# A chunked state-space mixer with a routed gate: an earlier state copy, and a sum of squares split between two engines

## The edit

Three things. In chunk 0 VectorE copies the new state (`S`) right behind its product for y; before, it did so behind two taps and `x_times_dt`. GpSimd adds the upper two of the four channel groups of `ysq` onto the lower two, at the end of its chunk's work, and VectorE's sum reads two groups and no longer four. And VectorE's sum for a chunk stands no longer at the end of that chunk but in the next one, behind `over_rms` and the product `yo` and ahead of the first tap and of y; that of the last chunk stands ahead of the last two `over_rms`. TensorE's and ScalarE's programs stay as they are.

```diff
--- before.py
+++ after.py
@@ -199,6 +199,7 @@
         pads_written, seq0_loaded = sem("pads_written"), sem("seq0_loaded")
         corrected, bank4_open, seeded = sem("corrected"), sem("bank4_open"), sem("seeded")
         ssq_done, half_ready, fin_gated = sem("ssq_done"), sem("half_ready"), sem("fin_gated")
+        ysq_halved = sem("ysq_halved")
         ea_loaded = [sem(f"ea_loaded{b}") for b in range(2)]
         const_ready, pstep = sem("const_ready"), sem("pool_setup_step")
         wtr_done, wtr_evac = sem("wtr_done"), sem("wtr_evac")
@@ -559,6 +560,8 @@
                         products(s + 1, 0)
                     if not (first and c == 0):
                         root(n - 1, (c - 1) % CPS)
+                    pool.wait_ge(sq_done, n + 1)
+                    pool.tensor_tensor(ysq[:, 0:2 * P], ysq[:, 0:2 * P], ysq[:, 2 * P:4 * P], ALU.add).then_inc(ysq_halved, 1)
                     if more and c > 1:
                         gather(s + 1, 1 - b, ((0, 1), (2, 3))[c - 2], None if first else 4 * s)
 
@@ -1085,10 +1088,10 @@
 
             def channel_sums(n, c):
 
-                dve.wait_ge(sq_done, n + 1)
+                dve.wait_ge(ysq_halved, n + 1)
                 if not (isinstance(n, int) and n < 2):
                     dve.wait_ge(ssq_done, n - 1)
-                nc.vector.tensor_reduce(ysh[:, c % 2, :], ysq[:, :].rearrange("p (k t) -> p t k", t=P), AX.X, ALU.add).then_inc(half_ready, 1)
+                nc.vector.tensor_reduce(ysh[:, c % 2, :], ysq[:, 0:2 * P].rearrange("p (k t) -> p t k", t=P), AX.X, ALU.add).then_inc(half_ready, 1)
 
             def over_rms(n, c):
 
@@ -1113,6 +1116,8 @@
                     if c > 0:
                         dve.wait_ge(yoff_done, 3 * s + c)
                         nc.vector.tensor_tensor(yo[:, :, :], k4(bank[5][:, :]), eab[:, b, :, tok], ALU.mult).then_inc(yo_ready, 1)
+                    if not first_chunk(first, c):
+                        channel_sums(n - 1, (c - 1) % CPS)
                     if conv_now:
                         conv(s + 1, 1 - b, 2 * c, (1,))
                     dve.wait_ge(yd_done, n + 1)
@@ -1125,20 +1130,18 @@
                         if not first:
                             dve.wait_ge(gated, n)
                         nc.vector.tensor_tensor(y[:, c, :, :], k4(bank[4][:, :]), sz[:, b, :, tok], ALU.mult).then_inc(gated, 1)
+                        dve.wait_ge(snew_done, 3 * s + 1)
+                        nc.vector.tensor_copy(S[:, :], bank[5][:, :]).then_inc(S_ready, 1)
                     if conv_now:
                         conv(s + 1, 1 - b, 2 * c, (2,))
                     if c < CPS - 1 or more:
                         x_times_dt(n + 1, (c + 1) % CPS)
                     if conv_now:
                         conv(s + 1, 1 - b, 2 * c, (3,))
-                    if c < CPS - 1:
-
+                    if c in (1, 2):
                         dve.wait_ge(snew_done, 3 * s + c + 1)
-                        if c == 0:
-                            nc.vector.tensor_copy(S[:, :], bank[5][:, :]).then_inc(S_ready, 1)
-                        else:
-                            dve.wait_ge(Sd_ready, 2 * s + c)
-                            nc.vector.tensor_tensor(S[:, :], bank[5][:, :], Sd[:, :], ALU.add).then_inc(S_ready, 1)
+                        dve.wait_ge(Sd_ready, 2 * s + c)
+                        nc.vector.tensor_tensor(S[:, :], bank[5][:, :], Sd[:, :], ALU.add).then_inc(S_ready, 1)
                     if c < CPS - 1 or more:
                         masked(n + 1, (c + 1) % CPS)
                         B_by_token(n + 1)
@@ -1148,13 +1151,13 @@
                             head_tokens(s + 1, 1 - b, 0, ZT)
                         if c == 2:
                             head_tokens(s + 1, 1 - b, ZT, XT)
-                    channel_sums(n, c)
 
             main(0, 0, True, True)
             with dve.Fori(0, SEQS // 2 - 1) as p:
                 main(2 * p + 1, 1, False, True)
                 main(2 * p + 2, 0, False, True)
             main(SEQS - 1, 1, False, False)
+            channel_sums(NCH - 1, CPS - 1)
             over_rms(NCH - 2, CPS - 2)
             over_rms(NCH - 1, CPS - 1)
 
```

## The program it belongs to

```python
x  = L0_attn_x                                  # (16, 512, 256)
xn = _layernorm(x)
# mixer, on xn (normalised again, with norm_w and norm_b)
zxbcdt = xn2 @ in_proj_w.T                      # z 512 | xBC 768 | dt 8
xBC = silu(conv4(xBC) + conv_b)                 # causal, 4 taps, by channel
...
Y_diag = einsum(C, B, L, X)                     # inside a chunk
Y_off  = einsum(C, state before the chunk, exp(a_cum))
y = Y_diag + Y_off + D * xs
y = y * silu(z)
y = y * rsqrt(mean(y**2, -1) + EPS) * rms_w     # the sum of squares over 512 channels
s = xn + y @ out_proj_w.T
# gate: each token takes one of 8 experts
g = silu(expert[idx(token)](xn))
out = x + s * g
```

## Baseline

| | before |
|---|---|
| median of three runs | 850.69 us |
| the profiled execution, its own time | 850.32 us |
| its span in the profile | 848.2 us |
| mean granted TensorE clock, share of full speed | 0.979 |
| TensorE matmul (PE) busy | 725.5 us, 86% |
| VectorE (DVE) busy | 671.5 us, 79% |
| ScalarE (ACT) busy | 592.5 us, 70% |
| GpSimd (POOL) busy | 489.9 us, 58% |
| PE on the chain that ended last | 50% |
| DVE on that chain | 16% |

### One profiled run, no edit

The page is one execution under the profiler, slowest core; times in us unless marked ns, Lnnn a source line. Parts: engine busy times, 40 slices in busy tenths (PEclk is TensorE's granted clock), DMA queues, the critical chain, the costliest instruction groups (busy, mean ns, idle before and its releaser), DMA issues.

```text
span 848.2 us, 17017 instructions
## 1 busy us (share of the span) xinstructions
PE 725.5 (86%) x5002; PEld 514.8 (61%) x5002; DVE 671.5 (79%) x1291; ACT 592.5 (70%) x1130; POOL 489.9 (58%) x615
## 2 busy tenths in 40 slices
PE   5574466599989999999999999999999999999973
PEld 3574432487956576566657666666656656665752
DVE  4999877643478989798988889798898979888871
ACT  5686633465677786968777686967778696777760
POOL 7387777665554654645565464645555464556563
PEclk9999997699999999999999999999999999999997
DMA  6876472698850142331404142240514234140410
GB/s 188 312 262 216 176 254 99 189 298 269 260 145 13 39 121 63 98 101 51 137 15 139 54 110 70 82 127 25 139 40 122 60 94 116 37 140 17 112 38 25
DMA packets 70475, 102.88 MB, mean 121 GB/s; under 512 B 11129, under 2 KB 51393, under 8 KB 70433
## 3 DMA queue, kind: packets, MB, share of 16 engines
q1 hardware_dynamic: 58801, 73.28, 29.6%
q0 software_dynamic: 10528, 28.27, 10.1%
q10 hardware_dynamic: 1104, 0.79, 0.3%
HBM read 64.94 MB, written 37.36 MB: 121 GB/s over the span
## 4 chain that ended last, share of the span: by engine, by line
PE 50%; DVE 16%; ACT 10%; issue 9%; POOL 8%; DMA 5%; SPq 1%; DVEq 0%; ACTq 0%; POOLq 0%
PE bank L1394 11%; PE bank L1260 8%; PE bank L1255 7%; DVE xc L988 6%; POOL sorted_scratch L446 5%; PE bank L1415 4%; PE bank L1408 4%; PE bank L1333 3%; DMA ffn_x<-sorted_scratch 2%; PE bank L1322 2%; PE bank L1433 2%; ACT sz L656 2%; ACT Em L704 2%; PE bankL L1322 2%; PE bank L1302 2%
## 5 line engine op out<-in xcount | busy, mean ns | idle before, releaser
L988 DVE SCALAR_TENSOR_TENSOR xc<-bank,conv_w_scaled,xc 128x511 f32<-128x511 f32 (+2 forms) x288 | 213.9, 743 | 26.5 <-ACT xc L636 22.9
L546 POOL TENSOR_TENSOR y<-y,sz 128x512 f32<-128x512 f32 x48 | 61.3, 1276 | 166.9 <-DVE y L1121 166.8
L1255 PE MATMUL bank<-xT,w_in 128*128 128x512 f16 x576 | 142.4, 384 | 5.7 <-DVE xc L988 3.2
L1394 PE MATMUL bank<-w_out,y 128*128 128x256 f32 x512 | 124.3, 386 | 7.2 <-DVE BT L1044 3.9
L708 ACT ACTIVATE xsT<-bank 128x512 f32<-128x512 f32 x64 | 38.0, 594 | 109.5 <-PE bank L1333 109.5
L1394 PEld LDWEIGHTS bank<-w_out,y 128*128 128x128 f32 x512 | 94.6, 190 | 25.0 <-issue 6.7
L1260 PE MATMUL bank<-xT,w_in 128*128 128x512 f16 x372 | 90.7, 380 | 22.2 <-DVE S L1138 21.0
L1255 PEld LDWEIGHTS bank<-xT,w_in 128*128 128x128 f16 x576 | 56.9, 104 | 59.3 <-issue 7.8
L636 ACT ACTIVATE xc<-bank,conv_bias_all,conv_w_scaled 128x512 f32<-128x512 f32 x96 | 74.2, 774 | 22.7 <-PE bank L1255 21.9
L1039 DVE SCALAR_TENSOR_TENSOR Em<-Em,bank 128x1024 f32<-128x1024 f32 x64 | 77.4, 1210 | 5.7 <-ACT Em L704 5.7
L722 ACT ACTIVATE bank<-xc,D_by_channel 128x128 f32<-128x128 f32 x256 | 79.2, 366 | 0.0
(11 more groups left out here) (234 smaller groups left out, 1668.3 us busy)
## 6 DMA issues: line engine op xcount, KB each, us to landing
ea_by_channel<-ea_scratch SPq DMA_DIRECT2D x30, 512.0 KB, 8.0
ffn_x<-sorted_scratch SPq DMA_DIRECT2D x72, 128.0 KB, 3.7
gate_scratch<-ffn_gate POOLq DMA_DIRECT2D x72, 128.0 KB, 4.0
xT_scratch<-xTs SPq DMA_DIRECT2D x16, 512.0 KB, 3.5
xT<-xT_scratch SPq DMA_DIRECT2D x16, 512.0 KB, 9.9
out<-ob SPq DMA_DIRECT2D x16, 512.0 KB, 10.6
xg<-in_L_attn_x SPq DMA_DIRECT2D x15, 512.0 KB, 5.1
xin<-in_L_attn_x SPq DMA_DIRECT2D x15, 512.0 KB, 3.5
```

The source lines that it names most:

```text
L988: nc.vector.scalar_tensor_tensor(xc[:, b, u, tap:], bank[u % 2][:, 0:SEQ - tap], cws[:, u, TAPS - 1 - tap:TAPS - tap], xc[:, b, u, tap:], ...
L1255: last = mm(bank[u % 2][:, :], wz[:, w, k, DI + u * P:DI + (u + 1) * P], xT[:, b, a, k, :], start=(i == 0), stop=(i == 3 * KT - 1))
L1394: last = mm(bank[3][:, 2 * P:], y[:, c, k, :], wo[:, k, :], start=(k == 0), stop=(k == ZT - 1))
```

## A guess before measuring

The prediction took TensorE, with almost no idle time in the main loop, and VectorE, nearly as full, to bound the kernel. Its terms: 850.7 - 9 + 1.3 = 843 us, range 834 to 851 us.

## On the chip

Change in run time: -1.2%.

| | before | changed |
|---|---|---|
| median of four runs each | 851.47 us (848.12 to 854.17) | 839.65 us (839.35 to 843.38) |
| ratio | | 0.9877, 95% interval 0.9849 to 0.9905 |
| profiled execution, its own time | 850.32 us | 839.35 us |
| its span | 848.2 us | 837.2 us |
| VectorE busy | 671.5 us | 633.2 us |

What follows compares the result with a forecast made beforehand.

Steps and rivals of the forecast that it cites:

- The main cause: Chunk 0: TensorE's z_in waits 1.50 us per sequence for the state copy; copying right behind y closes this gap.
- a gain of TensorE lasts only as far as VectorE keeps up: Main loop: TensorE has almost no idle time, VectorE is nearly as full, so VectorE limits what a TensorE gain brings.
- VectorE's taps are bounded by ScalarE: Chunk 0: VectorE's three taps wait for ScalarE and end at 588.50 us as before; yo moves from 590.03 to about 589.0 us.
- The strongest rival: ScalarE's taps absorb chunk 0's gain; the sum delays the state 0.5 us in chunks 1 and 2: 865 us; slower by over 1%: 0.07.
- The gain per sequence: Main loop: 0.6 us gained per sequence, times 15, 9 us in all.
- the shortened sum: VectorE's sum ahead of y: half the elements, an estimated 0.5 us, giving back half of what yo gains.
- 0.1 us was forecast for chunk 3: Chunk 3: the sum leaves the path to over_rms, 0.1 us more gained.
- the late place of the sum: Chunk 2: the later sum costs VectorE 0.5 us, but TensorE has about that much slack at the state.
- the 0.58 us: Chunk 1: TensorE already waits 0.58 us for the state sum, which would come about 0.5 us earlier, not 1.5.
- The first sequence: No cost was forecast here: GpSimd's addition, about 0.73 us, fits its idle time save at the end of the program.
- The end of the program: VectorE's last sum waits for GpSimd's addition ahead of an over_rms on the path: about 1.3 us lost.
- GpSimd's load in the middle: GpSimd's addition, about 0.73 us, fits into its idle time, save at the end of the program.

## Afterwards

### Why the prediction was right, and where its terms were off

The prediction was 843 us: some 9 us gained in the loop, by closing a wait of TensorE as far as VectorE lets it through, and 1.3 us lost at the end of the program. The median was 839.65 us, the ratio 0.9877. The mechanism of the gain was the one forecast; the sizes were off on both sides.

**The main cause.** TensorE's matmuls for the next sequence (`z_in`) waited 1.50 us per sequence for VectorE's state copy in chunk 0. The early copy closes that wait. But VectorE's product `yo` of chunk 1 stands behind taps that wait for ScalarE and behind the whole sum of 1.03 us, so with the copy moved alone VectorE's next state sum came 12.46 us behind y of chunk 0, where it had come 12.65 us behind it, and TensorE waited 0.95 us there. With the sum shortened too, to 0.42 us, it came 11.83 us behind. Neither part does it alone. With the copy moved alone a middle sequence took 37.43 us, with GpSimd's addition alone 37.44 us, against 37.63 us before; with both it took 36.58 us, and 36.59 us with the sum in its old place. 0.2 and 0.2 us apart make 1.05 us together. The step of the prediction that a gain of TensorE lasts only as far as VectorE keeps up was right. The Trainium skill, page "Perfetto Trace Analysis", section "Optimization Strategies", advises to optimize the engines that block the critical path while the matmul engine idles; by that rule the trace agrees for the pair, and it shows that here two such steps were needed to get the matmuls going.

**VectorE's taps are bounded by ScalarE: right.** The prediction said that VectorE's convolution taps of chunk 0 would end when they did, as they wait for ScalarE, and that the product `yo` of chunk 1 would move up from 8.88 to about 7.8 us behind y of chunk 0. It moved to 7.74 us. The taps waited 0.58 us for ScalarE after the change and 0.59 us before it. The strongest rival, that the taps would absorb the whole gain of chunk 0 and the sum ahead of y then delay the state, falls with this: the state sum of chunk 1 came 0.82 us earlier.

**The gain per sequence: mis-sized.** The prediction took 0.5 us for the shortened sum. It takes 0.42 us by its row, and from its start to that of the next instruction only 0.33 us pass. `yo`, too, moved by 1.14 us where 1.0 us was forecast. So the state sum of chunk 1 came 0.82 us earlier, where 0.5 us was forecast, and the rest of the sequence added 0.23 us, where 0.1 us was forecast for chunk 3. A middle sequence gained 1.05 us in place of 0.6 us; 14 sequences make 14.7 us, where 15 were to make 9 us. The step by which the late place of the sum would cost VectorE in chunk 2 but not TensorE was right: y of chunk 2 came 0.49 us earlier where y of chunk 1 had come 0.82 us earlier, and TensorE kept its 0.82 us at the next `z_in`. When the late sum was left whole (1.03 us), TensorE's slack was used up and a middle sequence took 37.74 us. One row was read too strongly: the 0.58 us for which TensorE was said to wait already at the state sum of chunk 1 was idle time of its weight load, and its matmuls there began 0.09 us behind those ahead of them. The forecast did not use the number.

**The first sequence: missed.** The prediction gave GpSimd's addition no cost save at the end of the program. In the first chunk GpSimd also waits for the gate rows and issues four gathers; its addition started only at 253.09 us, and VectorE's sum waited 3.29 us for it, with y of chunk 1 behind it. The first sequence took 40.13 us in place of 37.18 us. With the first and last chunk summed by VectorE alone it took 37.74 us, so 2.4 us came with the addition in the first chunk. How the 0.56 us left divide is not shown, and there are two candidates. The whole sum stands ahead of y there. And the early copy itself waits in the first sequence, 1.17 us in that kernel and 1.18 us in the changed one, as TensorE has not made the new state yet; the prediction did not have this wait. With the copy moved alone it was 2.71 us, partly at a granted clock of 0.59, and the first sequence took 39.16 us with neither the addition nor a late sum.

**The end of the program: the wait was right, 0.96 us where 1.3 us was forecast.** The forecast was that VectorE's last sum would wait for GpSimd's addition. The last sum waited 4.06 us for it, where it had waited 2.04 us for ScalarE, and the last `out_proj` started 0.96 us later behind GpSimd's last gating of y; with no addition in the last chunk the 0.96 us were gone. The whole stretch behind the last y of a chunk 0 became 1.80 us longer. The other 0.84 us is the last `out_proj`, which took 3.25 in place of 2.41 us at a lower granted clock (0.58 in place of 0.78); the last section shows that this differs from execution to execution.

**GpSimd's load in the middle: right.** It took 46.3 us for 64 additions, and a middle sequence was not longer for it. VectorE's taps took 743 ns each before and after; in the changed kernel the 44 that had over 0.3 us of the addition beside them took 748 ns, the 195 that had none of it 741 ns. The Trainium skill, page "SBUF — State Buffer", section "Who interferes with whom", states that a VectorE instruction with at most one input in SBUF, outside its two-port modes, does not contend with GpSimd; the taps read one operand from PSUM, and the trace agrees to within 7 ns, or 1%.

The errors had opposite signs: 14.7 in place of 9 us gained, 4.75 in place of 1.3 us lost. The net gain of the loop and the end was 9.95 us where 7.7 us was forecast, and the first product for y, before which the change does nothing, came 1.01 us earlier in the profiled execution. So that the total was met within 3.4 us is in part luck: an error of 5.7 us and one of 3.4 us the other way stood against each other. The chances, too, had been slightly higher for a change within 1% (0.49) than for a gain over 1% (0.44), and the gain was 1.2%.

### What to carry to other kernels

When two engines are both nearly full, an idle gap of one shows where it waits, and not what closing it is worth: follow the second engine from there to the next place where the first waits for it, and count only what arrives. A part that is worth 0.2 us alone can be worth 0.85 us behind another, so test such parts together as well as one by one. When work is handed to an engine with much idle time, look at each chunk that is special, the first and the last above all: its queue may be held up just there. The same holds for work that is moved forward: here the early copy waited 1.18 us for TensorE in the first sequence and not at all in the middle ones.

### What the runs showed of the hardware that was not expected

**Halving a strided sum saves more than half.** VectorE's sum to 128 outputs took 1048 ns over four groups and 418 ns over two. These are the group rows of the kernel before and of the changed kernel:

```profile
L1091 DVE TENSOR_REDUCE ysq_sums<-ysq 128x128 f32<-128x512 f32 x64 | 67.1, 1048 | 2.3 <-ACT ysq L757 2.3
```

```profile
L1094 DVE TENSOR_REDUCE ysq_sums<-ysq 128x128 f32<-128x256 f32 x64 | 26.8, 418 | 9.6 <-POOL ysq L564 8.7
L564 POOL TENSOR_TENSOR ysq<-ysq 128x256 f32<-128x256 f32 x64 | 46.3, 723 | 0.0
```

The half that was taken away had cost 630 ns for 256 elements. Why was not tried.

**The granted clock of TensorE fell in short stretches, and not always in the same ones.** Windows of the changed kernel; the column behind the busy times is the granted clock, as a share of 2.4 GHz:

```profile
253.00:257.00 4.00, 3.81 (x9) 1.79 (x10) 3.15 (x6) 1.34 (x5) 2.08 (x3) 0.57 0.01 2
...
823.00:826.30 3.30, 3.25 (x8) 2.12 (x8) 0.00 (x0) 0.24 (x1) 1.92 (x3) 0.58 0.00 0
```

The first followed an idle time of 2.28 us, the second one of 3.24 us, and both stretches ran mostly at the lower level, 1.2 GHz. In the kernel whose first and last chunk are summed by VectorE, the first pair of matmuls of the first stretch stood behind an idle time of 2.21 us, ran at a granted clock of 1.00 and took 1.13 us, where it took 1.77 us in the changed kernel. The last `out_proj` alone took 2.41 us before, 3.25 us after and 3.75 us with the first and last chunk summed by VectorE, where the clock was 0.50. With the late, shorter sum and no early copy the same matmuls stood behind the same idle time of 3.23 us, ran at 1.00 and took 1.96 us:

```profile
842.00:843.96 1.96, 1.96 (x8) 1.40 (x8) 0.00 (x0) 0.20 (x1) 1.88 (x3) 1.00 0.00 0
```

So the idle time ahead does not alone decide it, and in four traced executions, one of each kernel, the same eight matmuls at the end took from 1.96 to 3.75 us. The length of a middle sequence, at a granted clock of 1.00, is the better measure: its mean was equal to 0.01 us in the three kernels that have both the early copy and GpSimd's addition and whose spans were 837.2, 837.4 and 841.1 us.
